# VectorE's last output rows of an attention moved behind the next phase's first norm, and expert bias rows spread by DMA

## The chip, the cores and the metric

The kernel runs on one core of one Trainium2 chip. The metric is the device time of one execution in microseconds (us), as the median of several executions; lower is better. The core's engines are TensorE (PE; its weight loads are PEld), VectorE (DVE), ScalarE (ACT), GpSimd (POOL) and SyncE (SP), which issues nearly all DMA transfers.

## The reference

The kernel computes a two-layer model on `x` (32 sequences of 64 rows, 128 wide) with a context of 1601 rows per sequence. Each of its six steps is `x = x + step(layernorm(x))`:

```
x = x + L0_xattn(norm(x), ctx, ctx, ...)   # attention over the first context rows
x = x + L0_attn(norm(x), ...)              # state-space block
x = x + L0_ffn(norm(x), ...)               # causal attention, then 8 experts, top 2 (Gelu)
x = x + L1_xattn(norm(x), ctx, ctx, ...)   # attention over all 1601 context rows
x = x + L1_attn(norm(x), ...)              # attention with rotary positions and ALiBi
x = x + L1_ffn(norm(x), ...)               # latent attention, then 4 experts, top 1 (Relu)
```

In the last step the experts have biases: `logits = x @ gate_w.T + gate_b`, `h = relu(x @ W1 + b1)` and `y = h @ W2 + b2`, of which the expert with the greatest logit is taken. The router's norm there is an RMS norm; all other norms that matter here subtract the mean.

## The kernel before

The 2048 rows are 16 tiles of 128 rows (`TILES`). Eight phases run one after another: a short attention (`xattn0`), the state-space phase (`ssm0`), a short attention (`ffn0a`), eight experts (`ffn0m`), the long cross attention (`xattn1`), a short attention (`attn1`), a short attention with a latent (`ffn1a`), four experts (`ffn1m`). The names in the profile are those of the tiles with the phase's name in front, without digits (`xattn_ya` of the first phase, `attn_ya`, `ffn1m_hn`).

All phases are put into one block. Each engine has one program, in which the phases' parts stand one behind the other, so no engine waits at a phase's end unless a semaphore makes it. What one phase tells the next is the tuple `Handoff` (L48): `rows_stored` and `finish_stores` for SP, `psum_free` for PE. Phases pass rows through scratch in HBM: SP stores the output tiles and loads them for the next phase.

**A short attention** (`attention_phase`, L57) works in four rounds of four tiles (`SLOTS`), in two groups of two (`GS`). A slot owns two PSUM banks, so group 0 owns banks 0 to 3 and group 1 banks 4 to 7. The order of the stages is written out by hand (`half` and `order`, from L234); every engine goes through the same order and runs its own part of each stage. The last stage of all is `out` of round 3, group 1: PE turns the attended values (L733) and multiplies by the output weights (L738), and VectorE's `finish` (L589) adds the kept rows: one addition for each tile (L601), or two where both the sum and a second base are stored (`keep_norm`, L597 and L599). Before that VectorE divides by the softmax's denominators (L582, L584). `out_ready` counts finished tiles. `psum_free` (L300) makes the next phase's PE wait until all 16 tiles are finished, and so until all eight banks are free.

A phase's first norm on VectorE begins with `bn_stats` and `bn_aggr` (L505 and L508 in an attention, L977 and L981 in the experts, L1365 and L1368 in the state-space phase). POOL then raises the variance to the power -1/2 (L373, L922, L1291), and VectorE normalises (L522 and L524, L995 or L997, L1378).

**The phases that follow a short attention** are four:

- `ssm0` after `xattn0`: VectorE's order is `stats(0)`, `stats(1)`, `normalise(0)`, `stats(2)`, `normalise(1)` and so on, four tiles each. PE waits for the banks, squares the state matrix (`power(1)`, L1465), transposes chunk 0 and 1 (L1474) and projects (L1482). SP loads the last four tiles only after `finish_stores` (L1279).
- `ffn0m` after `ffn0a`, and `ffn1m` after `ffn1a` (`moe_phase`, L746): VectorE waits for the weights, runs `norm_tiles(0)` for four tiles, then the chunks. PE waits for the weights and the banks, transposes chunk 0 (L1087, into banks 0 to 3), routes it (L1094) and goes on to the experts' first matmuls (L1105). ScalarE copies the transposed rows between (L941).
- `ffn1a` after `attn1`: VectorE computes the statistics of both groups, prepares the centred latent weights (`center_weights`, L542 to L546), and normalises group 0; PE waits for the banks and transposes (L623).

In `ffn1m` the bias rows of the second experts (`b2`, 512 numbers) and of the router (`gate_b`, 4 numbers) must stand in all 128 partitions. SP loads them as one row each (L896); PE multiplies them by a column of ones into `y_ps` (L1124, L1125); ScalarE copies them to `b2_rows` and `gb_rows` (L963, L964); PE waits for that (`rows_ready`) ahead of its first transpose. SP issues all loads of `ffn1m` after the stores of round 2 of `ffn1a`, then the two expert weights (L897, L898), then the stores of round 3.

```
def psum_free(pe):
    pe.wait_ge(out_ready, TILES)
```

## Time and profile before

| | us |
|---|---|
| median of 3 runs | 1648.24 |
| lowest and highest | 1646.68, 1651.17 |
| the profiled execution's own time | 1647.14 |
| its span, first to last instruction | 1645.3 |
| busy in the span: PE, PEld | 1541.1 (94%), 1240.3 (75%) |
| busy: DVE, ACT, POOL | 1096.3 (67%), 966.2 (59%), 598.5 (36%) |
| mean granted TensorE clock | 0.974 of full speed |

Most of the span is the cross attention, from about 350 us to 1270 us. The four phase changes that this case is about lie at 107, 262, 1393 and 1510 us. A busy share says what an engine did over the whole span; what a change at one of these places is worth must be read from the timeline there, at a resolution of tenths of a microsecond. A granted clock of 1.00 is TensorE at 2.4 GHz, 0.50 is 1.2 GHz.

### The profile page before, as it was taken

What the parts mean: (1) busy time and instruction counts of PE and PEld (TensorE: products, weight loads), DVE (VectorE), ACT (ScalarE), POOL (GpSimd) and SP (SyncE); (2) the same over time, 40 slices, a digit from 0 to 9 for tenths busy, and PEclk for the clock granted to TensorE, in tenths of its full rate; (3) what the DMA queues carried; (4) which work ended last, traced back from release to release, by engine and by line L of the source; (5) the groups of instructions that cost most, each with busy time, mean ns of one, the idle gap of its engine ahead of it and who ended that gap; (6) DMA issues with size and microseconds to landing.
All of it is one profiled execution on the core that took longest, in us unless ns stands there. A gap on an engine that the chain in (4) does not pass through costs nothing.

```text
span 1645.3 us, 47057 instructions
## 1 busy us (share of the span) xinstructions
PE 1541.1 (94%) x16867; PEld 1240.3 (75%) x16882; DVE 1096.3 (67%) x2684; ACT 966.2 (59%) x1894; POOL 598.5 (36%) x611
## 2 busy tenths in 40 slices
PE   7989688998899999999999999999999898898998
PEld 5655574766588888888888888888887676676676
DVE  4466474555777777778778787777774665786444
ACT  3545354333577777777777777777776233454432
POOL 3431473123535253443535344353440443442000
PEclk9989898998999999999999999999999999998999
DMA  1120112004354544545454454545443001012000
GB/s 48 34 75 1 44 43 92 22 25 116 78 133 127 141 113 129 129 124 130 128 134 118 124 132 124 139 117 131 122 104 84 16 21 47 18 34 96 20 21 18
DMA packets 101201, 137.82 MB, mean 84 GB/s; under 512 B 26552, under 2 KB 70841, under 8 KB 100598
## 3 DMA queue, kind: packets, MB, share of 16 engines
q1 hardware_dynamic: 100100, 136.10, 32.1%
q8 instruction: 60, 0.98, 0.2%
q10 hardware_dynamic: 1010, 0.48, 0.1%
q14 instruction: 31, 0.25, 0.1%
HBM read 46.97 MB, written 10.49 MB: 35 GB/s over the span
## 4 chain that ended last, share of the span: by engine, by line
PE 85%; DVE 8%; ACT 2%; issue 2%; DMA 1%; POOL 1%; SPq 0%; POOLq 0%; DVEq 0%; ACTq 0%
PE xattn_ps_o L2260 12%; PE xattn_ps_b L2245 12%; PE xattn_ring L2222 12%; PE xattn_ring L2210 5%; PE xattn_ring L2206 5%; PE ffn1m_y_ps L1115 4%; PE ffn0m_y_ps L1115 4%; PE ffn0m_hid_ps L1105 4%; PE ffn1m_hid_ps L1105 3%; DVE xattn_part_max L2104 2%; DVE attn_nmax L576 1%; PE xattn_ps L725 1%; PE ffn1a_ps L725 1%; PE attn_ps L725 1%; PE ssm_pj L1482 1%
## 5 line engine op out<-in xcount | busy, mean ns | idle before, releaser
L2104 DVE TENSOR_REDUCE xattn_part_max<-xattn_ring 128x1 f32<-128x400 f32 (+1 forms) x1024 | 518.4, 568 | 169.5 <-PE xattn_ring L2222 162.0
L2011 ACT ACTIVATE xattn_expo<-xattn_ps_b 128x512 f32<-128x512 f32 (+1 forms) x832 | 442.9, 604 | 85.0 <-PE xattn_ps_b L2245 82.0
L2245 PE MATMUL xattn_ps_b<-xattn_q_block,xattn_k_block 104*128 104x256 f32 (+1 forms) x1664 | 344.3, 301 | 2.2 <-DVE xattn_q_block L2116 1.5
L2222 PE MATMUL xattn_ring<-xattn_k_hi,xattn_q_bd_r 128*128 128x400 f32 (+1 forms) x1024 | 320.2, 373 | 3.9 <-DVE xattn_part_max L2104 3.9
L2245 PEld LDWEIGHTS xattn_ps_b<-xattn_q_block,xattn_k_block 104*128 104x128 f32 (+1 forms) x1664 | 281.1, 185 | 40.3 <-issue 13.3
L1921 POOL TENSOR_TENSOR xattn_k_lo<-xattn_k_full,xattn_k_hi 128x400 fp32r<-128x400 f32 (+1 forms) x128 | 133.4, 1042 | 482.1 <-ACT xattn_k_full L1983 477.3
L2260 PE MATMUL xattn_ps_o<-xattn_expo,xattn_v 128*32 128x128 f32 x6656 | 208.3, 274 | 0.0
L2260 PEld LDWEIGHTS xattn_ps_o<-xattn_expo,xattn_v 128*32 128x32 f32 x6656 | 173.9, 110 | 25.2 <-issue 18.3
L2222 PEld LDWEIGHTS xattn_ring<-xattn_k_hi,xattn_q_bd_r 128*128 128x128 f32 x1024 | 170.3, 189 | 24.9 <-issue 15.7
L2210 PE MATMUL xattn_ring<-xattn_w_kv,xattn_c 128*128 128x128 f32 (+1 forms) x832 | 114.1, 275 | 0.0
L2210 PEld LDWEIGHTS xattn_ring<-xattn_w_kv,xattn_c 128*128 128x128 f32 (+1 forms) x832 | 105.2, 188 | 10.7 <-issue 0.9
L2206 PE MATMUL xattn_ring<-xattn_c,xattn_w_kv 128*128 128x400 f32 (+1 forms) x256 | 107.6, 501 | 0.0
L1979 ACT ACTIVATE xattn_k_hi<-xattn_ring,xattn_cols 128x400 fp32r<-128x400 f32 (+1 forms) x128 | 76.4, 597 | 46.6 <-PE xattn_ring L2206 46.4
L1995 ACT ACTIVATE xattn_v<-xattn_ring 128x512 f32<-128x512 f32 (+1 forms) x128 | 66.2, 517 | 34.6 <-PE xattn_ring L2210 31.5
L2123 DVE RECIPROCAL xattn_r_sb<-xattn_ring 128x256 f32<-128x256 f32 x32 | 56.3, 1758 | 32.4 <-PE xattn_ring L2267 32.4
L1983 ACT ACTIVATE xattn_k_full<-xattn_ring,xattn_cols 128x400 f32<-128x400 f32 (+1 forms) x128 | 75.9, 593 | 0.0
L1115 PEld LDWEIGHTS ffn1m_y_ps<-ffn1m_w,ffn1m_hid 128*128 128x128 f32 x512 | 57.9, 192 | 6.6 <-issue 5.0
L1115 PEld LDWEIGHTS ffn0m_y_ps<-ffn0m_w,ffn0m_hid 128*128 128x128 f32 x512 | 57.9, 192 | 6.3 <-issue 4.8
L1115 PE MATMUL ffn1m_y_ps<-ffn1m_w,ffn1m_hid 128*128 128x128 f32 x512 | 59.4, 276 | 3.3 <-ACT ffn1m_hid L947 3.3
L1115 PE MATMUL ffn0m_y_ps<-ffn0m_w,ffn0m_hid 128*128 128x128 f32 x512 | 59.4, 276 | 3.0 <-ACT ffn0m_hid L947 3.0
L1913 POOL TENSOR_TENSOR xattn_q_block<-xattn_q_top,xattn_block_mask 64x1024 fp32r<-64x1024 f32 x32 | 60.4, 1886 | 4.9 <-PE xattn_ps_b L2245 4.5
L1913 POOL TENSOR_TENSOR xattn_q_block<-xattn_q_rest,xattn_block_mask 32x1024 fp32r<-32x1024 f32 x32 | 60.4, 1887 | 1.9
(435 smaller groups left out, 2489.3 us busy)
## 6 DMA issues: line engine op xcount, KB each, us to landing
xattn_k_block<-xattn_k_hi SPq DMA_DIRECT2D x256, 100.1 KB, 2.2
xattn_k_block<-xattn_k_hi SPq DMA_DIRECT2D x256, 100.0 KB, 2.2
xattn_c<-ctxT SPq DMA_DIRECT2D x31, 800.5 KB, 4.1
xattn_k_block<-xattn_k_lo SPq DMA_DIRECT2D x128, 100.1 KB, 2.2
xattn_k_block<-xattn_k_lo SPq DMA_DIRECT2D x128, 100.0 KB, 2.2
ffn0m_w<-moe_w SPq DMA_DIRECT2D x2, 1024.0 KB, 6.7
ffn1m_w<-moe_w SPq DMA_DIRECT2D x2, 1024.0 KB, 8.4
xattn_x<-x SPq DMA_DIRECT2D x16, 64.0 KB, 2.2
```

Source lines behind the costliest of these rows:

```text
L1105: nc.tensor.matmul(hid_ps[:, n % HB], w1_s[:, n], hT[:], start=True, stop=True).then_inc(hid_in_psum, 1)
L1115: m = nc.tensor.matmul(yf[:, e * P:(e + 1) * P], hid[:, n, t * P:(t + 1) * P], w2_s[:, n], start=k == 0, stop=k == BE - 1, skip_group_chec ...
L1913: return nc.gpsimd.tensor_tensor(dst[rows].rearrange("p (k h q) -> p k h q", k=BLOCKS, h=hb), src.unsqueeze(2).broadcast_to([n, BLOCKS, hb ...
L1921: nc.gpsimd.tensor_tensor(k_lo[:, a:a + w], k_full[:, c % 2, 0:w], k_hi[:, a:a + w].bitcast(F32), ALU.subtract).then_inc(k_lo_ready, 1)
L1979: nc.scalar.activation(k_hi[:, a:a + w], src[:, 0:w], ACT.Identity, bias=col("L1_xattn_bk")).then_inc(k_ready, 1)
L2011: nc.scalar.activation(expo[n % EXPOS][0:kn, half * 512:half * 512 + 512], ps_b[0:kn, h % SCORES], ACT.Exp).then_inc(exp_ready, 1)
L2104: nc.vector.tensor_reduce(part_max[:, j, c:c + 1], src[:, 0:CK[c][1]], AX.X, ALU.max).then_inc(first_max, 1)
L2206: nc.tensor.matmul(dst[:, 0:w], w_kv[:, 0], c_t[par][:, a:a + w], start=True, stop=True).then_inc(k_in_psum, 1)
L2210: m = nc.tensor.matmul(dst[0:kn, t * P:(t + 1) * P], c_t[par][:, k0:k0 + kn], w_kv[:, 1], start=True, stop=True, skip_group_check=True)
L2222: nc.tensor.matmul(dst[:, 0:w], q_bd_r[par][:, j * Q:(j + 1) * Q], k_hi[:, a:a + w], start=True, stop=True).then_inc(first_in_psum, 1)
L2245: m = nc.tensor.matmul(ps_b[0:kn, h % SCORES, blk % 2 * BC:(blk % 2 + 1) * BC], k_block[par][:, blk, k0:k0 + kn], q_block[par][:, blk * BC ...
L2260: m = nc.tensor.matmul(ps_o[g * VW:(g + 1) * VW, s2 * Q:(s2 + 1) * Q], v_t[par][0:kn, n, j], expo[n % EXPOS][0:kn, j * Q:(j + 1) * Q], sta ...
```

## The change

Two edits, the first at four places.

**Order.** `finish` of an attention leaves its stage order for the last round's last group. It is handed to the next phase as `finish_rows`, and that phase's VectorE calls it after a piece of its own: after `stats(0)` in `ssm0`, after the whole of `norm_tiles(0)` in `ffn0m` and `ffn1m`, and after `normalise(0, 0)` in `ffn1a`. In the two expert phases PE first waits only for banks 0 to 3 (14 tiles finished), runs `turn(0)` and `route(0)`, and only then waits for the rest. Phases behind another kind of phase get an empty `finish_rows`.

**Bias rows.** `b2_rows` and `gb_rows` are loaded by DMAs whose source is repeated for each of the 128 partitions. The two matmuls, ScalarE's two copies, the tiles `b2_s` and `gb_s`, and the waits on `rows_in_psum` and `rows_ready` go.

```diff
-        def psum_free(pe):
-            pe.wait_ge(out_ready, TILES)
+        def psum_free(pe, banks=8):
+            pe.wait_ge(out_ready, TILES - GS if banks == 4 else TILES)
+
+        def finish(dve, i, g):
+            for s in slots_of(g):
+                dve.wait_ge(out_in_psum, count(i, s))
+
+                dve.wait_ge(kept, count(i, s))
+                if i:
+                    dve.wait_ge(stored[s], i * (16 * len(outs)))
+                if keep_norm:
+                    nc.vector.tensor_tensor(y_a[s][:], ps[s][:, 0, 0:P], h_kept[s][:], ALU.add).then_inc(out_a_ready, 1)
+                    dve.wait_ge(out_a_ready, count(i, s))
+                    nc.vector.tensor_tensor(y_b[s][:], y_a[s][:], x_kept[s][:], ALU.add).then_inc(out_ready, 1)
+                else:
+                    nc.vector.tensor_tensor(y_a[s][:], ps[s][:, 0, 0:P], x_kept[s][:], ALU.add).then_inc(out_ready, 1)
+
+        def finish_rows(dve):
+            finish(dve, ROUNDS - 1, GROUPS - 1)
...
+                if i == 0 and g == 0 and before:
+                    before.finish_rows(dve)
                 if i == 0 and g == GROUPS - 1:
                     bias_rest()
...
-                      "split": split_qkv, "scores": maxima, "weigh": divide, "out": finish})
+                      "split": split_qkv, "scores": maxima, "weigh": divide, "out": lambda i, g: None if i == ROUNDS - 1 and g == GROUPS - 1 else finish(dve, i, g)})
...
         if b1:
-            loads += [(b1_s, dr[b1]), (b2_s, dr[b2]), (gb_s, dr[gate_b])]
+            loads += [(b1_s[:], dr[b1]), (b2_rows[:].rearrange("p e d -> p (e d)"), dr[b2].broadcast_to([P, E * P])), (gb_rows[:], dr[gate_b].broadcast_to([P, E]))]
...
-            if b2:
-                act.wait_ge(rows_in_psum, 1)
-                nc.scalar.activation(b2_rows[:].rearrange("p e d -> p (e d)"), y_ps[:, 0, 0, 0:E * P], ACT.Identity)
-                nc.scalar.activation(gb_rows[:], y_ps[:, 0, 1, 0:E], ACT.Identity).then_inc(rows_ready, 1)
...
             norm_tiles(0)
+            before.finish_rows(dve)
             over_chunks(dve, step)
...
-            before.psum_free(pe)
+            before.psum_free(pe, banks=4)
...
-            if b2:
-                nc.tensor.matmul(y_ps[:, 0, 0, 0:E * P], ones[:], b2_s[:], start=True, stop=True)
-                nc.tensor.matmul(y_ps[:, 0, 1, 0:E], ones[:], gb_s[:], start=True, stop=True).then_inc(rows_in_psum, 1)
-                pe.wait_ge(rows_ready, 1)
             turn(0)
             route(0)
+            before.psum_free(pe)
             over_chunks(pe, step)
...
             stats(0)
+            before.finish_rows(dve)
             stats(1)
             normalise(0)
```

## Rows read from the trace of the kernel before

**Rows 1.** The page's chain that ended last, share of the span by engine.
```profile
PE 85%; DVE 8%; ACT 2%; issue 2%; DMA 1%; POOL 1%; SPq 0%; POOLq 0%; DVEq 0%; ACTq 0%
```

**Rows 2.** Timeline, `ffn1a` to `ffn1m`: start, length, engine, line, operation [idle before].
```profile
1508.58 0.29 DVE L584 TENSOR_TENSOR ffn1a_att<-ffn1a_ps,ffn1a_rden 128x128 f32<-128x128 f32 x1
...
1510.70 0.87 DVE L977 BATCH_NORM_STATS2 ffn1m_mom<-ffn1m_xa 128x6 f32<-128x128 f32 x4
...
1510.91 2.04 PE L1124 MATMUL ffn1m_y_ps<-ffn1m_b,ffn1m_ones 1*128 1x512 f32 x2 [0.80 <-DVE ffn1a_yb L599]
...
1513.76 0.17 ACT L964 ACTIVATE ffn1m_gb_rows<-ffn1m_y_ps 128x4 f32<-128x4 f32 x1
1513.85 0.88 DVE L995 TENSOR_SCALAR ffn1m_hn<-ffn1m_xa,ffn1m_rstd 128x128 f32<-128x128 f32 x4 [1.47 <-POOL ffn1m_rstd L922]
...
1514.29 1.08 PE L1087 MATMUL ffn1m_hid_ps<-ffn1m_ident,ffn1m_hn 128*128 128x128 f32 x4 [1.12 <-DVE ffn1m_hn L995]
...
1517.88 7.45 PE L1105 MATMUL ffn1m_hid_ps<-ffn1m_hT,ffn1m_w 128*128 128x512 f32 x13
```

**Rows 3.** Timeline, `ffn0a` to `ffn0m`.
```profile
260.56 0.29 DVE L584 TENSOR_TENSOR ffn0a_att<-ffn0a_ps,ffn0a_rden 128x128 f32<-128x128 f32 x1
...
262.68 0.87 DVE L977 BATCH_NORM_STATS2 ffn0m_mom<-ffn0m_xa 128x6 f32<-128x128 f32 x4
...
265.36 1.12 DVE L997 TENSOR_SCALAR ffn0m_hn<-ffn0m_xa,ffn0m_mv,ffn0m_rstd 128x128 f32<-128x128 f32 x4 [1.48 <-POOL ffn0m_rstd L922]
...
265.85 1.15 PE L1087 MATMUL ffn0m_hid_ps<-ffn0m_ident,ffn0m_hn 128*128 128x128 f32 x4 [3.76 <-DVE ffn0m_hn L997]
...
269.66 6.90 PE L1105 MATMUL ffn0m_hid_ps<-ffn0m_hT,ffn0m_w 128*128 128x512 f32 x9
```

**Rows 4.** Timeline, `xattn0` to `ssm0`, with SyncE's last row load.
```profile
106.03 0.29 DVE L584 TENSOR_TENSOR xattn_att<-xattn_ps,xattn_rden 128x128 f32<-128x128 f32 x1
...
107.60 0.29 DVE L601 TENSOR_TENSOR xattn_ya<-xattn_ps,xattn_x_kept 128x128 f32<-128x128 f32 x1 [0.34 <-PE xattn_ps L738]
107.81 0.86 DVE L1365 BATCH_NORM_STATS2 ssm_mom<-ssm_x 128x6 f32<-128x128 f32 x4
...
109.06 0.87 DVE L1365 BATCH_NORM_STATS2 ssm_mom<-ssm_x 128x6 f32<-128x128 f32 x4
...
109.52 0.37 SPq L1279 DMA_DIRECT2D ssm_x<-x_after  x1
...
113.02 1.24 PE L1474 MATMUL ssm_pt<-ssm_ident,ssm_hn 128*128 128x128 f32 x4 [1.04 <-DVE ssm_hn L1378]
```

**Rows 5.** Timeline, `attn1` to `ffn1a`.
```profile
1391.12 0.29 DVE L584 TENSOR_TENSOR attn_att<-attn_ps,attn_rden 128x128 f32<-128x128 f32 x1
...
1393.34 0.48 DVE L505 BATCH_NORM_STATS2 ffn1a_mom<-ffn1a_x 128x6 f32<-128x128 f32 x2
...
1395.80 0.35 DVE L522 TENSOR_SCALAR ffn1a_hn<-ffn1a_x,ffn1a_mv,ffn1a_rstd 128x128 f32<-128x128 f32 x1 [0.62 <-POOL ffn1a_rstd L373]
...
1396.29 0.90 PE L623 MATMUL ffn1a_ps<-ffn1a_ident,ffn1a_hn 128*128 128x128 f32 x2 [3.19 <-DVE ffn1a_hn L522]
```

**Rows 6.** Windows at the half clock: stretch, us, busy by engine, PEclk, DMA share, GB/s.
```profile
108.00:118.30 10.30, 7.71 (x17) 4.16 (x18) 10.04 (x53) 3.12 (x5) 6.24 (x7) 0.50 0.33 82
265.06:275.30 10.24, 8.52 (x19) 4.96 (x20) 1.50 (x6) 3.59 (x6) 4.99 (x2) 0.50 0.11 32
1391.46:1405.10 13.64, 7.87 (x30) 6.35 (x31) 6.43 (x31) 3.74 (x13) 4.48 (x13) 0.50 0.08 21
1510.92:1521.16 10.24, 8.34 (x20) 5.02 (x21) 4.84 (x34) 2.22 (x5) 1.21 (x2) 0.50 0.19 53
```

**Rows 7.** SyncE's timeline: the bias rows' loads; then DMA issues, KB, us to landing.
```profile
1496.64 0.77 SPq L896 DMA_DIRECT2D ffn1m_b<-moe_b  x2
...
ffn1m_w<-moe_w SPq DMA_DIRECT2D x2, 1024.0 KB, 8.4
...
ffn1m_xa<-ffn_mid SPq DMA_DIRECT2D x4, 256.0 KB, 3.2
```

More of the change, by code:

```diff
@@ L41, in tiles_by_position @@
     return x.rearrange("(b t q) d -> t q b d", b=B, q=4)
-Handoff = namedtuple("Handoff", "rows_stored finish_stores psum_free space_free sems")
+Handoff = namedtuple("Handoff", "rows_stored finish_stores psum_free space_free finish_rows sems")
 def end_phase(nc, sems):
@@ L742, in _ @@
                       "shift1": lambda i, g: subtract_max(i, g * GS + 1), "turn_probs": turn_probs, "weigh": weigh, "turn_att": turn_att, "out": output})
-        return Handoff(rows_stored, finish_stores, psum_free, lambda eng: None, sems)
+        return Handoff(rows_stored, finish_stores, psum_free, lambda eng: None, finish_rows, sems)
 def moe_phase(nc, block, retired, side, before, dr, name, *, x_in, base_in, out, E, w1, w2, router, norm, gamma, beta=None, act_func=None,
@@ L775, in moe_phase @@
         b1_s = sb("b1", [P, BLK]) if b1 else None
-        b2_s = sb("b2", [1, E * P]) if b2 else None
         b2_rows = sb("b2_rows", [P, E, P]) if b2 else None
@@ L781, in moe_phase @@
         route_s = sb("route_s", [P, TC, E])
-        gb_s = sb("gb", [1, E]) if gate_b else None
         ones = sb("ones", [1, P])
@@ L812, in moe_phase @@
         wait_carried = sem("wait_carried")
-        rows_in_psum = sem("rows_in_psum", b2)
-        rows_ready = sem("rows_ready", b2)
         logits_copied = sem("logits_copied")
@@ L843, in moe_phase @@
         stored = sem("stored")
-        loads = [(rt_s, dr[router]), (cols, dr["cols"]), (ident, dr["ident"]), (iota, dr["iota"])]
+        loads = [(rt_s[:], dr[router]), (cols[:], dr["cols"]), (ident[:], dr["ident"]), (iota[:], dr["iota"])]
         if b1:
-            loads += [(b1_s, dr[b1]), (b2_s, dr[b2]), (gb_s, dr[gate_b])]
+            loads += [(b1_s[:], dr[b1]), (b2_rows[:].rearrange("p e d -> p (e d)"), dr[b2].broadcast_to([P, E * P])), (gb_rows[:], dr[gate_b].broadcast_to([P, E]))]
         xv = x_in.rearrange("(i t p) d -> i p t d", t=TC, p=P)
@@ L895, in _ @@
             for dst, src in loads:
-                sp.dma_start(dst[:], src).then_inc(weights_loaded, 16)
+                sp.dma_start(dst, src).then_inc(weights_loaded, 16)
             sp.dma_start(w1_s[:], dr[w1]).then_inc(w1_loaded, 16)
@@ L1018, in find_gates @@
                     if gate_b:
-                        if isinstance(i, int) and i == 0:
-                            dve.wait_ge(rows_ready, 1)
                         m = nc.vector.tensor_tensor(lg[:, :, 0:E], logits, gb_rows[:].unsqueeze(1).broadcast_to([P, TC, E]), ALU.add)
@@ L1121, in step @@
                         route(i + 1)
-            if b2:
-                nc.tensor.matmul(y_ps[:, 0, 0, 0:E * P], ones[:], b2_s[:], start=True, stop=True)
-                nc.tensor.matmul(y_ps[:, 0, 1, 0:E], ones[:], gb_s[:], start=True, stop=True).then_inc(rows_in_psum, 1)
-                pe.wait_ge(rows_ready, 1)
             turn(0)
             route(0)
+            before.psum_free(pe)
             over_chunks(pe, step)
-        return Handoff(rows_stored, finish_stores, psum_free, lambda eng: None, sems)
+        return Handoff(rows_stored, finish_stores, psum_free, lambda eng: None, lambda dve: None, sems)
 def state_space_phase(nc, block, retired, side, before, dr, name, *, x_in, out):
@@ L1582, in _ @@
                 add_out(1, c)
-        return Handoff(rows_stored, finish_stores, psum_free, lambda eng: None, sems)
+        return Handoff(rows_stored, finish_stores, psum_free, lambda eng: None, lambda dve: None, sems)
 def cross_attention_phase(nc, block, retired, side, before, dr, name, *, x_in, out):
@@ L2373, in _ @@
             project(B, ring[:, 1])
-        return Handoff(rows_stored, finish_stores, psum_free, space_free, sems)
+        return Handoff(rows_stored, finish_stores, psum_free, space_free, lambda dve: None, sems)
 def build(nc, dr, out):
```

12 lines of the change are left out of this document (removed).

## The prediction

> **What bounds the kernel now.** I read the page's chain first: it lies on PE for 85% of the span and on DVE for 8% [rows 1]. So work that is moved on another engine counts only where PE stands waiting for it. Then the timeline at the four places where a short attention hands over, to see what PE waits for there. They are one picture. DVE issues its last softmax division, sits until PE has turned and multiplied, adds the last two tiles' rows, and only then begins the next norm; PE's next transposes wait for that norm. Between the division and the norm's first instruction lie 2.12 us at `ffn1m` (1510.70 - 1508.58) [rows 2], 2.12 at `ffn0m` (262.68 - 260.56) [rows 3], 1.78 at `ssm0` (107.81 - 106.03) [rows 4] and 2.22 at `ffn1a` (1393.34 - 1391.12) [rows 5]. PE's waits for the norm at these places are 1.12, 3.76, 1.04 and 3.19 us. Last I read the windows, since around all four places PE runs at the half clock (1.2 GHz) for 10.2 to 13.6 us [rows 6]; work in the part of it that is dense costs twice its time.
>
> **The shift at each place.** DVE's instructions overlap a little: the first statistics start 0.21 us after the addition ahead of them (107.81 - 107.60) [rows 4]. I take 0.21 us as the distance behind the last division too, since nothing else is left to wait for: the first chunk's rows come from the first round, and were there before, as DVE had no gap ahead of the statistics.
>
> *ffn1m.* The norm starts at 1508.58 + 0.21 = 1508.79 instead of 1510.70, so 1.91 us earlier. From its first statistics to its first normalised tile it needs 3.15 us (1513.85 - 1510.70), POOL's steps in it [rows 2]; this length stays, so the first tile comes at 1511.94 and the transposes at 1512.38 instead of 1514.29. Gain 1.91 us. This needs both edits. The bias rows' chain on PE and ACT starts with the last output row and ends at 1513.93 [rows 2]; left in, it would hold the transposes there, and only 0.36 us would be won.
>
> *ffn0m.* The same 1.91 us (262.68 - 260.77) [rows 3]; there are no bias rows. The transposes go from 265.85 to 263.94.
>
> *ssm0.* Only `stats(0)` moves ahead. It starts at 106.24 and takes 1.25 us (109.06 - 107.81) [rows 4]; then two additions of 0.21 us each, their operands ready by now; then `stats(1)` at 107.91 instead of 109.06. What is won is DVE's idle time between division and additions: 1.15 us. DVE is busy for 10.04 of the next 10.30 us [rows 6], so the gain is carried on to chunk 1's transposes at 113.02, which are PE's last wait for DVE there.
>
> *ffn1a.* The first normalised tile comes 2.01 us earlier (1393.34 - 1391.33), at 1393.79 [rows 5]. But PE here still waits for all eight banks, so for the additions behind four normalising instructions (about 0.26 us each, 1.03) and two additions (0.5): 1395.3, and with the 0.14 us from DVE to PE (1396.29 - 1395.80 - 0.35) 1395.5 instead of 1396.29. That is 0.8 us, and since both tiles are normalised by then, the second transpose no longer waits and 0.1 more comes with it. Gain 0.9 us.
>
> **What is removed and added.** Three matmul steps on PE and two on ACT go; they are in the 1.91 us and are not counted again. The spread loads replace two small ones in SP's queue, so SP issues nothing more. They move 256 KB where 2 KB went, ahead of the two 1024 KB weights. They are issued by 1497.4; the nearest row has 256 KB landing 3.2 us after its issue [rows 7], so at 1500.6. DVE, ACT and PE wait for these loads, and DVE's last output rows are now behind that wait, but it is needed only at 1508.79: 8 us of cover. The weights issued right behind them land some 3 us later at worst, by about 1509.6 (1498 + 8.4 + 3.2), and are needed at about 1516 (1517.88 - 1.91) [rows 2, 7]. Cost 0, bounds 0 and, if the rows in between were to hold the weights beyond 1516, 1 us.
>
> **What is late next.** In the expert phases the last rows wait behind four normalising instructions: they are done about 3 us later (at `ffn0m` 265.7 instead of 262.7). PE needs their banks at the experts' first matmul, 269.66 - 1.91 = 267.75, so 2 us of slack [rows 3]. Queued behind them on DVE are the gates, which wait for PE's routing anyway. On SP the last stores, and behind these the second chunk's rows, move by 3 us; the second norm follows the gates, and PE asks for it only behind all first matmuls (at `ffn0m` from 269.66 on, nine of them taking 6.90 us [rows 3]) and two groups of output matmuls. Hidden. At `ssm0` the last row load goes out 0.1 to 0.4 us later than 109.52; its statistics come behind chunk 1's norm, at least 3.5 us after the issue (113.02), and that becomes about 2.1 us, against 3.2 for a load of its size [rows 4, 7]. Should it be late, the third chunk's norm waits, which PE needs only behind chunk 0's projection. Cost 0, bound 0.3 us.
>
> **Sum.** 1.91 + 1.91 + 1.15 + 0.9 = 5.87 us. Against the profiled execution: 1647.14 - 5.87 = 1641.3 (its span 1645.3 would be 1639.4). That execution is 1.10 us under the median, so for the median 1648.24 - 5.87 = 1642.4 us. What a measurement of this kernel can tell from no change is 0.3%, 4.9 us; the forecast passes it by 1 us.
>
> **The clock.** The fall comes ahead of, or amid, the work that moves, and full clock returns at 118.3, 275.3, 1405.1 and 1521.2 [rows 6]. The sum takes it that the return moves with the dense matmuls. At `ffn0m` these run at half speed from 269.66 to 275.3, 5.6 us, at `ffn1m` from 1517.88 to 1521.2, 3.3 us [rows 2, 3, 6]. If the return stays where it was, a microsecond won ahead of it is worth half. Three stretches are alike within 0.1 us and the fourth is 3.4 us longer [rows 6]; that much more or less of half speed, where work is dense, is worth 1.7 us. A shift of 1 to 2 us brings such a change in some executions and none in others, and what it gives in the one is about what the others lose, so I take the plain sum for the middle. The Trainium skill ("TensorE: Matmul & The Clock Gate", What's actually happening) says that the monitor behind the clock runs by itself and doesn't start anew with a kernel's work; by that the returns would keep their moments unless they jump, and where none jumps the sum would be half, the first rival.
>
> **Rivals.**
> *The returns keep their moments.* All four gains are halved: 2.9 us, 1645.3. For it: the three alike stretches. Against it: at `ffn0m` the dense work starting at 267.75 would leave half speed for 7.5 us, more than any place shows. Chance 0.22.
> *The returns come a step sooner at two places, or the clock is still up when the transposes come.* At `ffn0m` PE's idle time shrinks from 3.76 to 1.85 us, and the clock fell only at 265.06, after the new start of 263.94 [rows 3, 6]. Against its staying up altogether: at `ffn1m` it fell with PE idle for only 0.80 us [rows 2]. 3.4 us more: 9.3 us, 1638.9. Chance 0.15. The same page (Why this matters for your kernels) advises to keep idle gaps between matmul bursts short so the clock stays up; `ffn1m`'s row contradicts that as a sufficient rule.
> *Late rows bind.* If PE's second bank wait or SP's row loads end last in the expert phases, each gives back up to 1 us: 1644.4. Chance 0.07. Slack of 2 us speaks against it.
> *Slower: the spread loads come late.* At `ffn1m` DVE's wait for all loads now stands ahead of the last rows. 128 reads of the same 2 KB could be slow, no row shows one. It decides from 1508.79 on, 11.4 us after issue; each microsecond beyond costs one, and only past 17.3 us (five times the row of 256 KB [rows 7]) is the whole gain gone; at 23 us the kernel stands at 1654. Chance 0.03.
> The plain sum keeps 0.53.
>
> **How the numbers follow.** The predicted time is 1642.4. The range goes from the clock's gift (1638.9) to the halved case (1645.3) with 1.2 us on top for the scatter of the runs (three of them lie 4.5 us apart): 1638.9 to 1646.5. Under 1643.3 (faster by over 0.3%) lie the clock's gift (0.15), some 0.44 of the plain sum's 0.53 and a little of the others (0.03): 0.62. Slower by over 0.3%: 0.02. Within: 0.36.
>
> **What would show it.** Right: the norm's first statistics 0.2 us behind the last division at all four; the rows' additions behind it; PE's wait for `ffn0m_hn` down from 3.76 to about 1.85 us; in `ffn1m` no L1124 and L1125, first transposes about 3.8 us behind the last division instead of 5.7. From the division to PE's first dense matmul 7.4 us at `ffn1m` and 7.2 at `ffn0m`, instead of 9.3 and 9.1. Wrong: PE naming the additions or a DMA there, a gap on DVE ahead of the statistics, or half-clock stretches whose length grew by as much as the work moved.

## The result, and the profile after

| | before | after |
|---|---|---|
| median of the runs, us (4 each) | 1648.29 | 1638.76 |
| lowest and highest | 1646.68, 1651.17 | 1638.67, 1639.45 |
| the profiled execution: time, span | 1647.14, 1645.3 | 1638.71, 1636.9 |
| busy PE, DVE | 94%, 67% | 94%, 67% |
| mean granted clock of the profiled execution | 0.974 | 0.978 |

The ratio is 0.9942 [0.993, 0.9955]: the changed kernel is faster by 9.5 us where 5.9 were forecast, and 0.1 us below the low end of the range. Later, on other occasions, the changed kernel was timed twelve more times and came out less fast, at 1641.9 us in the mean. All sixteen executions give 1641.1, so 7.2 us under the kernel before (1648.3, the mean of its 104 executions in this study). Both numbers matter below. The kernel before, timed on each of five occasions, had means from 1647.8 to 1648.7, so a comparison across occasions can be off by up to 1 us.

The page's chain reads as before [rows 1]:

```profile
PE 86%; DVE 8%; ACT 2%; issue 2%; POOL 1%; DMA 1%; SPq 0%; POOLq 0%; DVEq 0%; ACTq 0%
```

Now the timeline of the changed kernel at the two expert phases, DVE's and PE's lines together: start, length, engine, line, operation [idle before it and what ended it]. They answer to [rows 2, 3].

```profile
257.37 0.29 DVE L603 TENSOR_TENSOR ffn0a_att<-ffn0a_ps,ffn0a_rden 128x128 f32<-128x128 f32 x1
257.59 0.88 DVE L974 BATCH_NORM_STATS2 ffn0m_mom<-ffn0m_xa 128x6 f32<-128x128 f32 x4
...
260.28 1.11 DVE L994 TENSOR_SCALAR ffn0m_hn<-ffn0m_xa,ffn0m_mv,ffn0m_rstd 128x128 f32<-128x128 f32 x4 [1.49 <-POOL ffn0m_rstd L923]
261.31 0.28 DVE L311 TENSOR_TENSOR ffn0a_ya<-ffn0a_ps,ffn0a_h_kept 128x128 f32<-128x128 f32 x1
...
260.77 1.14 PE L1083 MATMUL ffn0m_hid_ps<-ffn0m_ident,ffn0m_hn 128*128 128x128 f32 x4 [1.87 <-DVE ffn0m_hn L994]
262.84 1.88 PE L1090 MATMUL ffn0m_hid_ps<-ffn0m_rt,ffn0m_hT 128*128 128x8 f32 x8 [0.93 <-ACT ffn0m_hT L942]
264.57 1.20 PE L1101 MATMUL ffn0m_hid_ps<-ffn0m_hT,ffn0m_w 128*128 128x512 f32 x1
...
1500.59 0.29 DVE L603 TENSOR_TENSOR ffn1a_att<-ffn1a_ps,ffn1a_rden 128x128 f32<-128x128 f32 x1
1500.80 0.87 DVE L974 BATCH_NORM_STATS2 ffn1m_mom<-ffn1m_xa 128x6 f32<-128x128 f32 x4
...
1503.96 0.87 DVE L992 TENSOR_SCALAR ffn1m_hn<-ffn1m_xa,ffn1m_rstd 128x128 f32<-128x128 f32 x4 [1.47 <-POOL ffn1m_rstd L923]
...
1504.40 1.09 PE L1083 MATMUL ffn1m_hid_ps<-ffn1m_ident,ffn1m_hn 128*128 128x128 f32 x4 [2.28 <-DVE ffn1m_hn L992]
...
1508.05 1.20 PE L1101 MATMUL ffn1m_hid_ps<-ffn1m_hT,ffn1m_w 128*128 128x512 f32 x1
```

Read each place from its last division, so that what came earlier in the kernel drops out. The statistics follow it by 0.22 and 0.21 us. PE's transposes follow it by 3.40 and 3.81 us, where they followed by 5.29 and 5.71 [rows 2, 3]: 1.89 and 1.90 us won. DVE's additions of the late rows (from 261.31) now run while PE transposes and routes.

The same view at `ssm0` and `ffn1a`, with SyncE's last row load; it answers to [rows 4, 5].

```profile
106.05 0.29 DVE L603 TENSOR_TENSOR xattn_att<-xattn_ps,xattn_rden 128x128 f32<-128x128 f32 x1
106.26 0.86 DVE L1358 BATCH_NORM_STATS2 ssm_mom<-ssm_x 128x6 f32<-128x128 f32 x4
...
107.55 0.49 DVE L315 TENSOR_TENSOR xattn_ya<-xattn_ps,xattn_x_kept 128x128 f32<-128x128 f32 x2
107.95 0.86 DVE L1358 BATCH_NORM_STATS2 ssm_mom<-ssm_x 128x6 f32<-128x128 f32 x4
...
110.76 0.37 SPq L1272 DMA_DIRECT2D ssm_x<-x_after  x1
...
111.88 1.24 PE L1468 MATMUL ssm_pt<-ssm_ident,ssm_hn 128*128 128x128 f32 x4 [1.04 <-DVE ssm_hn L1371]
112.92 1.92 PE L1476 MATMUL ssm_pj<-ssm_hT,ssm_w_in 128*128 128x512 f32 x2
...
113.61 0.87 DVE L1358 BATCH_NORM_STATS2 ssm_mom<-ssm_x 128x6 f32<-128x128 f32 x4 [1.01 <-DMA ssm_x<-x_after]
...
1383.76 0.29 DVE L603 TENSOR_TENSOR attn_att<-attn_ps,attn_rden 128x128 f32<-128x128 f32 x1
1383.97 0.48 DVE L522 BATCH_NORM_STATS2 ffn1a_mom<-ffn1a_x 128x6 f32<-128x128 f32 x2
...
1387.46 0.48 DVE L315 TENSOR_TENSOR attn_ya<-attn_ps,attn_x_kept 128x128 f32<-128x128 f32 x2
...
1388.20 0.66 PE L628 MATMUL ffn1a_ps<-ffn1a_ident,ffn1a_hn 128*128 128x128 f32 x2 [2.60 <-DVE attn_ya L315]
```

At `ssm0` the transposes of chunk 1 come 5.83 us behind the division instead of 6.99 [rows 4]: 1.16 us. At `ffn1a` the transposes come 4.44 us behind instead of 5.17 [rows 5]: 0.73 us, and what PE waits for is now the addition `attn_ya`. The four gains make 1.16 + 1.89 + 0.73 + 1.90 = 5.7 us. The distances of the new order came out alike, within 0.1 us, in the other traces too; those of the old order vary, at `ffn1a` from 4.73 us (`ssm_only`, `ffn0m_only`) to 5.17 and at `ffn1m` from 5.71 to 6.03 (`ffn1a_only`), so that the local gain is 5.2 to 6.0 us and 5.7 is its value for this pair of traces. The profiled executions differ by 8.4 us, so 2.7 us come from elsewhere. The windows at the half clock show where; the first answers to 10.30 us before, the second to 10.24, the third to 13.64 and the fourth to 10.24 [rows 6]:

```profile
107.90:114.72 6.82, 5.28 (x15) 3.24 (x16) 5.74 (x35) 1.94 (x3) 2.93 (x3) 0.50 0.38 109
261.50:268.32 6.82, 5.89 (x15) 3.53 (x15) 1.26 (x6) 2.85 (x4) 2.84 (x1) 0.50 0.26 77
1384.48:1398.14 13.66, 8.15 (x34) 6.81 (x33) 6.71 (x33) 3.62 (x13) 5.63 (x13) 0.50 0.08 22
1503.94:1514.18 10.24, 8.94 (x20) 4.93 (x21) 5.23 (x32) 2.87 (x5) 0.00 (x0) 0.50 0.18 53
```

Two of the four stretches are 3.4 us shorter, and so are two that no edit touches, one in `ffn0a` (176 us) and one at the start of the long cross attention (from 398 us). Over the whole execution the half clock held for 73.6 us instead of 88.7.

### The profile page after: what moved, and what is told of

It is laid out like the page before. It is cut to its first block, busy times and chain, and to the rows that moved or that the text cites. A ratio compares the mean times of both kernels' runs of the same rounds, so it can differ in the third digit from the quotient of the medians.

```text
span 1636.9 us, 47047 instructions
## 1 busy us (share of the span) xinstructions
PE 1537.3 (94%) x16863; PEld 1237.6 (76%) x16878; DVE 1095.4 (67%) x2684; ACT 965.3 (59%) x1892; POOL 599.0 (37%) x611
## 4 chain that ended last, share of the span: by engine, by line
PE 86%; DVE 8%; ACT 2%; issue 2%; POOL 1%; DMA 1%; SPq 0%; POOLq 0%; DVEq 0%; ACTq 0%
PE xattn_ps_o L2254 12%; PE xattn_ps_b L2239 12%; PE xattn_ring L2216 12%; PE xattn_ring L2204 5%; PE xattn_ring L2200 5%; PE ffn1m_y_ps L1111 4%; PE ffn0m_y_ps L1111 4%; PE ffn1m_hid_ps L1101 4%; PE ffn0m_hid_ps L1101 3%; DVE xattn_part_max L2098 2%; DVE attn_nmax L595 1%; PE xattn_ps L730 1%; PE ffn1a_ps L730 1%; PE attn_ps L730 1%; PE xattn_ps_b L2297 1%
```

## Experiments

What the study had to tell apart: **the plain theory** (the gain is the local 5.7 us, and the clock adds to single executions what it takes from others), against **the clock's gift** (the earlier work makes the stretches shorter for good), against **half gains** (the returns stay put). All means below are compared with 1648.3, the mean of the kernel before. Its executions spread from 1645.0 to 1652.9, so the number of executions stands with each mean. The ratios are on record against the kernel before as it was timed on the same occasion.

| kernel | executions | median | mean | ratio to before |
|---|---|---|---|---|
| `ssm_only` | 10 | 1646.9 | 1647.5 | 0.9993 [0.9983, 1.0002] |
| `ffn0m_only` | 10 | 1647.1 | 1646.4 | 0.9988 [0.9975, 1.0001] |
| `ffn1a_only` | 10 | 1648.6 | 1649.0 | 1.0006 [0.9995, 1.0018] |
| `ffn1m_only` | 10 | 1647.5 | 1648.2 | 0.9994 [0.9984, 1.0005] |
| `first_two` | 8 | 1641.4 | 1642.2 | 0.9967 [0.9955, 0.9978] |
| `last_two` | 11 | 1646.1 | 1646.3 | 0.9991 [0.9982, 0.9999] |
| `bias_only` | 10 | 1648.7 | 1648.5 | 1.0008 [0.9998, 1.0018] |
| `order_only` | 10 | 1647.1 | 1646.3 | 0.9987 [0.9975, 1.0000] |
| `before_shifted` | 10 | 1647.9 | 1647.9 | 1.0004 [0.9994, 1.0013] |
| `after_shifted` | 5 | 1639.6 | 1640.1 | 0.9958 [0.9944, 0.9972] |
| `before_late` | 11 | 1650.6 | 1650.7 | 1.0015 [1.0006, 1.0024] |
| `after_late` | 5 | 1641.0 | 1641.3 | 0.9956 [0.9943, 0.9970] |
| `after_again` | 6 | 1643.1 | 1642.3 | 0.9966 [0.9953, 0.9978] |
| `after_third` | 6 | 1640.8 | 1641.4 | 0.9960 [0.9947, 0.9974] |
| `four_banks` | 5 | 1641.2 | 1641.4 | 0.9961 [0.9948, 0.9974] |
| `filled` | 5 | 1635.2 | 1634.3 | 0.9924 [0.9911, 0.9937] |
| `filled_four` | 6 | 1635.2 | 1635.4 | 0.9921 [0.9903, 0.9940] |
| `filled_more` | 4 | 1632.7 | 1632.9 | 0.9907 [0.9889, 0.9924] |

### One place at a time

Each of four kernels moves the late rows at one place only; the others keep the old order, and but for `ffn1m_only` the bias rows take the old way.

```diff
 # ssm_only, against the kernel before (the other three alike, at their place)
             stats(0)
+            before.finish_rows(dve)
             stats(1)
```

> Only ssm0's first statistics stand ahead of xattn0's last rows; all else as before. Theory 1 (the moved work is worth what the idle time was, and the rest of the gain is the clock's return, which comes at moments that the work does not set): the transposes of chunk 1 start 5.8 us behind the last division (before 7.0), and the half-clock stretch there ends a step sooner, as it did in the changed kernel, since up to this place the two are the same: 1.15 us from the order and about 1.15 us from the clock, 2.3 us up to the end of ssm0, perhaps more behind it. Theory 2 (every place gives its own part whatever the others do, the surplus of 3.7 us being spread over them by size): 1.9 us in all, no change of the half-clock stretches.

> Only ffn0m's first norm stands ahead of ffn0a's last rows. Theory 1: the first transposes 3.4 us behind the last division (before 5.3), 1.9 us from the order; the work now lies 3.2 us later against the clock than in the changed kernel, so its half-clock stretch may differ from that kernel's 6.8 us; the total is 1.9 plus or minus up to 1.7 us. Theory 2: 3.1 us, whatever the stretches do.

> Only ffn1a's first group's norm stands ahead of attn1's last rows. Theory 1: the first transposes 4.4 us behind the last division (before 5.2), 0.75 us from the order, and up to 1.7 us either way from the clock. Theory 2: 1.2 us.

> Only ffn1m: its first norm ahead of ffn1a's last rows, and the bias rows spread by the loads. Theory 1: the first transposes 3.8 us behind the last division (before 5.7), 1.9 us from the order and up to 1.7 us either way from the clock behind it. Theory 2: 3.1 us.

In each trace the place moved as forecast. PE's timeline of `ffn0m_only`:

```profile
259.89 0.33 PE L738 MATMUL ffn0a_ps<-ffn0a_ident,ffn0a_att 128*128 128x128 f32 x1 [0.34 <-DVE ffn0a_att L601]
260.05 1.02 PE L743 MATMUL ffn0a_ps<-ffn0a_w_out,ffn0a_attT 128*128 128x128 f32 x4
262.94 1.15 PE L1097 MATMUL ffn0m_hid_ps<-ffn0m_ident,ffn0m_hn 128*128 128x128 f32 x4 [1.87 <-DVE ffn0m_hn L1002]
```

The wait is 1.87 us, as in the full change, against 3.76 [rows 3]. But the times don't add up to the change's: by means the four gain 0.8, 1.9, -0.7 and 0.1 us, 2.1 together. Against the kernel before on the same occasion (31 executions, 1648.7 in the mean) it is 1.2, 2.4, -0.2 and 0.6, so 4.0, with an uncertainty of 3.5 us on the sum: neither the local 5.7 nor the change's 7.2 is excluded. Single places are below what ten executions can tell (a standard error of 0.5 to 0.9 us each), and `ffn0m_only` shows why: three of its ten executions lie at 1641.9 to 1644.9 us with a granted clock of 0.977 or 0.978, the other seven at 1645.9 to 1650.9 with 0.970 to 0.973. The granted clock separates them. A clock lower by 0.001 over 1640 us is 2 x 0.001 x 1640 = 3.3 us more of half clock, which costs half of that, 1.6 us, where the work is dense. Over the 104 executions of the kernel before, a straight line through time and clock gives 1.15 us for 0.001.

### Two places at a time

```diff
 # first_two: the new order in ssm0 and ffn0m alone; last_two: in ffn1a and ffn1m alone, with the bias rows
+            ahead_of_rows = top == 2
+            if not ahead_of_rows:
+                before.finish_rows(dve)
             norm_tiles(0)
+            if ahead_of_rows:
+                before.finish_rows(dve)
```

> ssm0 and ffn0m changed, ffn1a and ffn1m as before. Theory 1b: both falls' returns come a step sooner and so does the one at the cross attention's start, since up to there it is the changed kernel: 3.1 us from the order and about 3 from the clock, 1642.0 to 1642.7. Additive by the parts (1.9 + 1.7): 1644.6. By shares of the whole's 9.5 us: 1643.3.

> ffn1a and ffn1m changed (with the spread loads), ssm0 and ffn0m as before. By the timelines 0.75 + 1.9 = 2.65 us from the order. The difference between the whole and first_two is 1.3 us by the means, and the two parts alone gave -0.2 and 0.6 us by the means. So if the clock takes part of it back: 1 to 1.5 us, mean near 1647.1. If the timelines' gain comes through whole: 1645.7.

`first_two` gains 6.1 us by means, 3 us more than its local 1.16 + 1.89, and more than its parts alone (0.8 and 1.9; on their own occasion 1.2 and 2.4, and then the surplus of 2.5 us is within the scatter of three such means). `last_two` gains 2.0 us (1.6 on its own occasion) where 2.6 are local; its transposes stand 4.43 and 3.82 us behind the divisions. By this comparison what the clock adds comes with the first two places, and the last two add nothing beyond their own. The profile of `first_two` shows the stretches of 6.8 us at `ssm0` and at `ffn0m`, as the changed kernel's does.

### Bias rows and order apart

`bias_only` has the spread loads and the old order; `order_only` the new order and the old bias rows, so PE must wait for all eight banks before it can multiply them:

```diff
 # order_only, against the changed kernel; the loads and ScalarE's copies go back too
...
+            if b2:
+                before.psum_free(pe)
+                nc.tensor.matmul(y_ps[:, 0, 0, 0:E * P], ones[:], b2_s[:], start=True, stop=True)
+                nc.tensor.matmul(y_ps[:, 0, 1, 0:E], ones[:], gb_s[:], start=True, stop=True).then_inc(rows_in_psum, 1)
+                pe.wait_ge(rows_ready, 1)
             turn(0)
```

> The kernel before with the bias rows spread by the loads, and no order changed. The norm of ffn1m was what PE's first transposes waited for (its first tile at 1514.12, the bias rows ready at 1513.93), so nothing on the path is removed. Theory 1: the first transposes stay 5.7 us behind the last division, 0 us, with up to 0.3 us from the clock as PE is idle where it multiplied. Theory 2 (the spread loads are part of the surplus): 1 us or more faster. A rival: 1 us slower or more, if the 256 KB hold up the stores or the weights.

> The changed kernel with the bias rows by matmul and copy as before (all eight banks waited for in ffn1m). Theory 1: at ffn1m the matmuls for the bias rows now start behind the late additions (5.5 us behind the last division instead of 2.3), so the first transposes come about 8.9 us behind the last division against 3.8 in the changed kernel: 5 us slower than the changed kernel, 1643.8 us. Theory 2 (matmul and copies hide behind the norm as before): no slower than the changed kernel by more than 1.6 us.

Alone the bias edit gains nothing: the transposes stay 5.75 us behind the division, since PE's chain of bias rows ran in the time in which PE waited for DVE's norm anyway. PE's timeline of `order_only` at `ffn1m`, whose last division starts at 1506.46:

```profile
1506.97 1.34 PE L743 MATMUL ffn1a_ps<-ffn1a_w_out,ffn1a_attT 128*128 128x128 f32 x4
1511.91 2.04 PE L1131 MATMUL ffn1m_y_ps<-ffn1m_b_s,ffn1m_ones 1*128 1x512 f32 x2 [3.60 <-DVE ffn1a_yb L313]
1513.75 0.42 PE L1132 MATMUL ffn1m_y_ps<-ffn1m_gb,ffn1m_ones 1*128 1x4 f32 x2
1514.99 1.11 PE L1093 MATMUL ffn1m_hid_ps<-ffn1m_ident,ffn1m_hn 128*128 128x128 f32 x4 [0.81 <-ACT ffn1m_gb_rows L969]
```

The transposes stand 8.53 us behind the division instead of 3.81, and even 2.8 us later than in the kernel before (5.71): the rows that DVE now adds late stand ahead of PE's bias matmul. By means `order_only` is 5.2 us slower than the changed kernel, of which the distance at `ffn1m` explains 4.7 (8.53 - 3.81). It is still 2.0 us faster than the kernel before, as the three other places keep their gain. The half clock there lasts 17.1 us (from 1506.98). The two edits are one change; neither gains anything at `ffn1m` without the other.

### Is the clock tied to the start of the execution?

A memset ahead of the first norm delays all that follows; if the clock's moments were counted from the start of the execution, its meeting with the work would change, the same way in every run.

```diff
 # before_shifted, after_shifted (2048 and 1024 columns), in stats of the first attention
+                if i == 0 and g == 0 and not before:
+                    dve.wait_ge(x_loaded[0], 16 * LOADS)
+                    nc.vector.memset(pad[:], 0.0)
 # before_late, after_late (2048 columns), in normalise instead
+                if i == 0 and g == 0 and not before:
+                    nc.vector.memset(pad[:], 0.0)
```

> The kernel before with one VectorE memset of 2048 columns ahead of its first statistics, which moves everything behind it by the memset's length (1.1 to 2.2 us) and changes nothing else. Theory 1 (the clock's moments are tied to the execution's start, not to the work): the time grows by another amount than the memset's length, up to 3 us more or less, and the ends of the half-clock stretches keep to the same moments give or take whole steps while the work moves. Theory 2: the time grows by the memset's length within 0.5 us and the stretches move with the work.

> The changed kernel with one VectorE memset of 1024 columns ahead of its first statistics (half as long as the one of before_shifted). Theory 1: the time grows by another amount than the memset's length (0.5 to 1.1 us), and at least one half-clock stretch that was 6.8 us becomes 10.2 us or one of 10.2 us becomes 6.8. Theory 2: it grows by the memset's length, no stretch changes.

The first pair shifted nearly nothing: the memset (1.76 and 0.91 us) lay in a wait of DVE for a DMA that lasted longer anyway. It is inconclusive, and the second pair puts the memset behind that wait.

> The kernel before with the same memset of 1.77 us in the same place. Clock tied to the start: the time moves by another amount than 1.8 us, from 2 us faster to 3.5 slower than 1.8 us alone would make it. Clock at random: 1.8 us slower than before within 0.5 us, ratio 1.0011.

> The changed kernel with a VectorE memset of 2048 columns (1.77 us) between the first statistics and the first norm, where everything waits for it; all later work starts about 1.8 us later. Theory 1b with a clock tied to the execution's start: some returns are lost again, 1638.8 + 1.8 + 1.7 to 3.4, so 1642.3 to 1644. If the clock's moments come at random against the execution's start: 1640.6 within 0.5 us.

`before_late` is 2.4 us slower than the kernel before, for 1.8 us of memset; `after_late` is no slower than the mean of the changed kernel. Neither speaks for a clock tied to the start, but a few us of scatter stand against an effect of about the same size. The traces say more than the times. Six kernels have the same program up to `ssm0` (`bias_only`, the kernel before, `ffn1a_only`, `last_two`, `ffn1m_only`, `ffn0m_only`), and their first fall of the clock lies at 107.5, 108.05, 108.8, 109.1, 109.9 and 110.05 us behind their first instruction, while the last division ahead of it lies between 105.64 and 106.92. A clock whose moments were counted from the first instruction would not scatter like this. What sets its moments stays open.

### The changed kernel again

No edit: the changed kernel was run twice more, on other occasions.

> The changed kernel itself, once more, beside others. The four parts alone gave 1.9, 1.7, 0.2 and 1.3 us by the medians, 5.1 us in sum, and the whole gave 9.5. Theory 1a (the whole's four executions happened to find the clock well): the median moves up to 1641 to 1643. Theory 1b (the parts together move the work far enough against the clock that a step is won in nearly every execution, which no part does alone): 1639 again, scatter under 1.5 us.

> The changed kernel a third time. Ten executions so far: five from 1638.6 to 1639.5 at a mean granted clock of 0.977 to 0.978, five from 1640.9 to 1644.7 at 0.972 to 0.976. If the first four were a lucky draw: median 1641 to 1643 and a mean near 1641.5, both kinds of execution present. If the two sessions differ by something else (chip): all of one kind again.

They are the runs that decide on the size. The windows at the half clock of `after_again`'s profiled execution (1643.3 us, granted clock 0.972), the same four places:

```profile
107.72:117.96 10.24, 8.64 (x19) 4.54 (x20) 8.74 (x44) 3.13 (x5) 5.70 (x7) 0.50 0.32 82
264.72:271.56 6.84, 6.54 (x14) 3.89 (x15) 0.42 (x3) 2.92 (x5) 3.90 (x1) 0.50 0.26 77
1391.12:1404.78 13.66, 8.12 (x34) 7.09 (x34) 6.72 (x29) 2.96 (x10) 5.88 (x12) 0.50 0.08 22
1507.18:1517.42 10.24, 7.44 (x21) 4.69 (x21) 5.73 (x37) 1.84 (x4) 1.21 (x2) 0.50 0.10 27
```

The same kernel, and at `ssm0` the stretch is 10.24 us again instead of 6.82. It began only 0.18 us earlier. At 439 us there is one of 6.84 us that the first profile lacks; the total is 95.5 us, more than in the kernel before. The twelve new executions range from 1637.9 to 1646.1 us, with clocks from 0.972 to 0.977; the first four all had 0.977 or 0.978. So the first four were a draw from the good end of this spread, by 1641.1 - 1638.9 = 2.2 us in the mean. Of the 7.2 us of all sixteen, 5.7 are local. The rest, 1.5 us, is what the clock may add for good; the uncertainty of the difference of means is about 1.3 us, so by these alone it is hardly told from nothing. The clocks agree with it: 0.9752 in the mean against 0.9733, which by the working above is 1.9 x 1.15 = 2.2 us, and at most 1.9 x 1.6 = 3.0.

The two pairs with a memset are repeats of the same comparison, each on one occasion, and they came out higher: 7.8 us (`before_shifted` - `after_shifted`) and 9.4 us (`before_late` - `after_late`). Each against its own occasion, `after_again` gains 6.1 and `after_third` 6.4 us. These four, the first measurement left out, have a mean of 7.5 us, weighted by their scatter, with an uncertainty of 0.9. So the whole gain is 7 to 8 us, some 1.8 us more than the local one, and that the clock adds something in most executions is better supported than the sixteen executions alone show; its size is not, since the local part itself is known only as 5.2 to 6.0 us.

### Fewer banks in ffn1a

In `ffn1a` PE waited for the late addition. Here it waits for banks 0 to 3 only, and for the rest ahead of group 1:

```diff
-            if before:
+            if latent:
+                before.psum_free(pe, banks=4)
+            elif before:
                 before.psum_free(pe)
...
+                if latent and i == 0 and g == 1:
+                    before.psum_free(pe)
```

> The changed kernel, and in ffn1a PE too waits for banks 0 to 3 alone ahead of group 0's transposes, for the others ahead of group 1's. The transposes waited for the late additions (1388.20, the first normalised tile was there at 1386.78), so they come 1.2 us earlier; the statistics of the latent follow. 1.2 us faster than the changed kernel from the order, 0.6 to 1.2 in the mean after the clock; nothing if the second bank wait ends late, which the order excludes by some 5 us.

Timeline, PE's and DVE's lines at `ffn1a`:

```profile
1388.76 0.29 DVE L603 TENSOR_TENSOR attn_att<-attn_ps,attn_rden 128x128 f32<-128x128 f32 x1
...
1391.91 0.90 PE L632 MATMUL ffn1a_ps<-ffn1a_ident,ffn1a_hn 128*128 128x128 f32 x2 [1.62 <-DVE ffn1a_hn L539]
```

The transposes stand 3.15 us behind the division instead of 4.44: 1.3 us won there. The time is that of the changed kernel (1641.4 against 1641.1). Five executions can't tell 1.3 us from none.

### Filling TensorE's waits

If the half clock costs what the windows suggest, keeping PE at work while it waits should gain more than any reordering. In both expert phases identity matmuls go ahead of the first transposes and of the routing. Their results are never read; the bank is free then.

```diff
 # filled, against the changed kernel
+            def fill(n):
+                for _ in range(n):
+                    nc.tensor.matmul(hid_ps[:, 1, 0:2 * P], ident[:], ident[:].unsqueeze(1).broadcast_to([P, 2, P]), start=True, stop=True)
+
+            fill(3)
             turn(0)
+            fill(1)
             route(0)
 # filled_four: filled and four_banks together
 # filled_more: filled_four, with 1 such matmul between chunk 0 and 1 in ssm0,
 #   and in ffn1a 1 ahead of group 0's transposes and 2 ahead of the latent's
```

> The changed kernel, and in ffn0m and ffn1m PE multiplies the identity by itself (128 x 256 columns, result never read, into a bank that is free) three times ahead of its first transposes and once between these and the routing, where it stood waiting. If the half clock comes from PE's little activity there, the stretches at these two places get shorter by a step or vanish, 1.7 to 3.4 us for each place where one does: 1637.5 to 1640 in the mean. If the return's moment does not depend on that activity: no gain, and up to 1 us slower where the fill delays a transpose.

> The edits of filled and of four_banks together. If activity on PE in its waits is what keeps the clock: no half-clock stretch at ffn0m and ffn1m in the profile, and a mean of 1633 to 1636, clearly under the changed kernel's 1641. If filled had a lucky draw: 1638 to 1641.

> filled_four, and identity matmuls of 256 columns in ssm0 (one between the transposes of chunk 0 and 1) and in ffn1a (one ahead of group 0's transposes, two ahead of the latent's). At ffn1a the clock has fallen before and PE's waits of 1.6 and 1.9 us hold one and two of them at half speed. If activity shortens the stretch: the 13.7 us at ffn1a become 10.2 or less, up to 1.7 us faster than filled_four. If too little fits in: same time within 1 us, or up to 1 us slower where a fill delays the latent's transposes.

PE's timeline of `filled` at `ffn0m` (L1121 is the filling), and below it the row of the changed kernel that its last row is to be held against:

```profile
258.78 1.46 PE L1121 MATMUL ffn0m_hid_ps<-ffn0m_ident 128*128 128x256 f32 x6
260.71 1.10 PE L1083 MATMUL ffn0m_hid_ps<-ffn0m_ident,ffn0m_hn 128*128 128x128 f32 x4 [0.47 <-DVE ffn0m_hn L994]
261.65 0.60 PE L1121 MATMUL ffn0m_hid_ps<-ffn0m_ident 128*128 128x256 f32 x2
262.74 1.06 PE L1090 MATMUL ffn0m_hid_ps<-ffn0m_rt,ffn0m_hT 128*128 128x8 f32 x8 [0.49 <-ACT ffn0m_hT L942]
263.66 11.83 PE L1101 MATMUL ffn0m_hid_ps<-ffn0m_hT,ffn0m_w 128*128 128x512 f32 x27
```

```profile
264.57 10.69 PE L1101 MATMUL ffn0m_hid_ps<-ffn0m_hT,ffn0m_w 128*128 128x512 f32 x20
```

The transposes come no sooner (260.71 against 260.77). But PE's idle time ahead of them is 0.47 instead of 1.87 us (the filling itself takes up the rest), the routing takes 1.06 instead of 1.88 us, and by 275.5 us PE has done 27 of the experts' matmuls, where the changed kernel has done 20 by 275.3. The windows from 255 to 275 and from 1495 to 1515 us, first of the changed kernel, then of `filled`:

```profile
255.00:275.00 20.00, 16.44 (x108) 8.87 (x107) 8.62 (x47) 9.49 (x17) 6.65 (x3) 0.83 0.30 105
1495.00:1515.00 20.00, 16.25 (x111) 10.15 (x110) 9.81 (x59) 7.49 (x12) 1.21 (x2) 0.74 0.33 122
```

```profile
255.00:275.00 20.00, 18.27 (x124) 9.73 (x122) 9.41 (x50) 11.25 (x20) 6.65 (x3) 1.00 0.32 103
1495.00:1515.00 20.00, 18.13 (x107) 10.24 (x106) 11.00 (x62) 10.35 (x18) 2.41 (x4) 1.00 0.16 47
```

The granted clock stays at 1.00 at both places. This profile is of the fastest of five executions (1631.08 us, clock 0.984; the slowest has 1637.02 and 0.975), so other executions may have a stretch there. But none of the profiles of the three filled kernels has one at `ffn0m`, and only one at `ffn1m`, where all 17 profiles without filling have one at both places. The mean is 6.8 us under the changed kernel's; the three filled kernels together (15 executions) have 1634.4. `filled_four` shows one stretch of 3.4 us left at `ffn1m`, `filled_more` none there, and its stretch at `ffn1a` is 10.2 instead of 13.7 us. That last isn't shown to come of the filling there: `four_banks`, which fills nothing, has 10.2 us at `ffn1a` too. `filled_more` is the fastest kernel of the study by median and by mean, 15.3 us under the kernel before; its lead of 1.4 us over `filled` is within the scatter.

## Why the prediction was right and wrong

**The shift at each place: right.** Forecast 1.91, 1.91, 1.15 and 0.9 us; seen 1.90, 1.89, 1.16 and 0.73. The statistics follow the division by 0.21 us, PE's wait for `ffn0m_hn` is 1.87 us (forecast 1.85), the first dense matmul stands 7.20 us behind the division at `ffn0m` (forecast 7.2) and 7.46 at `ffn1m` (7.4). At `ffn1a` 0.9 was 0.17 too much: the transposes came 4.44 us behind the division where 1395.5 - 1391.12 = 4.38 was worked out, and the 0.1 us for the second transpose did not show, since the latent's second statistics come 6.55 instead of 7.29 us behind the division, 0.74 sooner.

**The bias rows: right, and for the reason given.** Cost 0 for the spread loads was right: the two are issued at 1489.15 and 1489.63 and DVE's statistics behind them waited for nothing (0.21 us behind the division). The weights landed 7.7 us after their issue, against 8.4 [rows 7]; the DMA issues of the changed kernel, KB and us to landing:

```profile
ffn1m_w<-moe_w SPq DMA_DIRECT2D x2, 1024.0 KB, 7.7
```

That the old way would hold the transposes was right too, but `order_only` held them for much longer than the "only 0.36 us would be won": the late rows also stand ahead of the banks' release, and the place became 2.8 us slower than before.

**What is late next: one term mis-sized, without a cost.** At `ssm0` the last row load was forecast 0.1 to 0.4 us later and went out 1.24 us later (110.76 against 109.52): SP's stores went out 0.4 to 0.6 us later (from 107.86 instead of 107.29, done at 108.66 instead of 108.24), and SP waited 2.0 us in all for them to land, where it had waited 1.2. SyncE's waits from 104 to 112 us, in the changed kernel (us in total, times, longest):

```profile
SPq L289 <- DVE xattn_ya L315: 6.5, 1, 6.5
SPq L293 <- DMA x_after<-xattn_ya: 2.0, 2, 1.2
```

Why the same two stores take 0.8 us longer to land was not tried. The bound for the statistics that need it was 0.3 us; DVE waited 1.01 us for it. It costs nothing that PE shows: from 112.92 on PE projects without a gap, as the text had it. In the expert phases the late rows hid as forecast: no PE wait names `ffn0a_yb` or `ffn1a_yb`.

**The clock: the step that failed.** "What it gives in the one is about what the others lose, so I take the plain sum for the middle." It gave 2.7 us in the profiled execution and some 3.8 in the median of the four (9.5 - 5.7), and the range's end, 9.3 us for two stretches a step shorter, was passed by 0.1 us: the stretches were shorter at four places, not two, and the other two lie outside the edited code. The low end should have carried the spread of whole executions. The three runs of before, 4.5 us apart, already showed it; 1.2 us on top at the upper end and nothing at the lower was inconsistent. Over sixteen executions the plain sum's 1642.4 stands 1.3 us from the mean of 1641.1, so the middle was nearly right and the draw was good. So the step that failed is that the clock takes back in some executions what it gives in others: in the first four it only gave, and over all comparisons it gave some 1.8 us in the mean. That this is a lasting gift is supported by `first_two` (3 us beyond its local gain) and by the two pairs with a memset (7.8 and 9.4 us); that it is small by `last_two` and by the last twelve executions. Why the stretches came out shorter at just these four places stays open, and that the first four executions found more of it than later ones was luck.

**The rivals.** *The returns keep their moments* (1645.3) is refuted for the whole: at `ffn0m` the return moved from 275.3 to 268.3. At `ffn1m` it came 6.98 us earlier (1514.18 against 1521.16), with 9.9 us won up to the first transposes (1514.29 - 1504.40). There about half of the last 2.9 us was indeed given back, 1.5 us: that is the whole from 9.9 us at 1504 to 8.4 at the end. *The clock's gift* is nearest to what happened in the first four executions, at four places instead of two. *Late rows bind* was seen at `ffn1a` alone, where PE waits for `attn_ya`, as the sum had it. *Slower, by late spread loads* did not happen.

**Idle gaps and the clock.** The prediction's reading was that `ffn1m`'s row contradicts short idle gaps as a sufficient rule. The changed kernel bears that out: its longest waits at the two places are 1.87 and 2.28 us, against 3.76 at `ffn0m` before, and the clock fell at both all the same. `filled` shows what did help: with PE at work in the waits, and idle for at most 0.89 us at a time, the clock stays at 1.00 at both places. The Trainium skill ("TensorE: Matmul & The Clock Gate", Why this matters for your kernels) advises to leave no long idle gaps between matmul bursts. The runs agree with its direction, with a gain of 6.8 us for the filling, and not with short gaps as enough: PE waited 0.80 us at most ahead of the fall at `ffn1m` [rows 2, 6]. Filling changes both how long PE is idle and how much it does, and no run parts the two.

## What to carry to other kernels

Where an engine finishes one phase and another waits for its first work of the next, look for the piece whose operands are ready and put it ahead of the piece whose results nobody asks for yet; then split what the waiting engine waits for, or the reorder brings nothing or a loss. Before taking a difference of a few us as the worth of an edit, look at each execution's granted clock, time the kernel on more than one occasion, and compare it with the old one of the same occasion. Where PE waits for another engine just ahead of dense matmuls, a few matmuls whose results are thrown away can be worth more than shortening the wait.

## What was not expected of the hardware

- The changed kernel's executions differ by 8.1 us (1637.9 to 1646.1) with the same work, and the longer ones have mostly the lower granted clock (0.972 to 0.978). In the kernel before the spread is 7.9 us.
- The half clock begins and ends at different moments in runs of the same work: at `ssm0` it fell between 107.5 and 107.9 us in three profiles of the changed kernel, and the stretch was once 6.8 and twice 10.2 us long. The same program up to `ssm0` had its stretch there at 10.2 us long in five profiles and at 6.8 in one (`ffn0m_only`).
- Gains of 1 to 2 us ahead of such a stretch can't be added up from single measurements: the four places alone gain 2.1 us by means (4.0 on their own occasion), the first two together 6.1, all four 7.2. Whether they truly fail to add is not shown; the uncertainty of the sum is 3.5 us.
- A load of 2 KB repeated for 128 partitions (256 KB moved) ahead of two loads of 1024 KB cost nothing that ten executions of `bias_only` could show.
